# GpSimd normalises chunks 1 to 3 of the feed-forward stages, and chunk 1 is turned in k-tile seven

### Which function is being tuned?

```python
def _layernorm(x, axis=-1, eps=1e-05):
    m = jnp.mean(x, axis=axis, keepdims=True)
    v = jnp.var(x, axis=axis, keepdims=True)
    return (x - m) / jnp.sqrt(v + eps)

def _moe_forward(x, w_router, wg, wu, wd, wg_s, wu_s, wd_s):   # 8 experts, top 2, inner width 176
    xf = x.reshape(-1, h)
    scores = jax.nn.softmax(xf @ w_router.T, axis=-1)
    topk_w, topk_idx = jax.lax.top_k(scores, K)
    topk_w = topk_w / (topk_w.sum(axis=-1, keepdims=True) + 1e-20)
    cw = (jax.nn.one_hot(topk_idx, E, dtype=xf.dtype) * topk_w[..., None]).sum(axis=1)
    g = jnp.einsum('th,ehi->tei', xf, wg)
    u = jnp.einsum('th,ehi->tei', xf, wu)
    eo = jnp.einsum('tei,eih->teh', jax.nn.silu(g) * u, wd)
    y = jnp.einsum('te,teh->th', cw, eo)
    y = y + jax.nn.silu(xf @ wg_s) * (xf @ wu_s) @ wd_s

x = x + _L0_attn_a_ref(_layernorm(x), ...)
x = x + _L0_ffn_ref(_layernorm(x), ...)
x = x + _L0_attn_b_ref(_layernorm(x), ...)
x = x + _L0_ffn_ref(_layernorm(x), ...)
```

### What does the change do?

In both feed-forward stages GpSimd computes the normalised rows of chunks 1, 2 and 3, in k-tile four of chunk 0 and k-tile ten of chunks 0 and 1; Vector keeps chunk 0. A new semaphore, `deviation_ready`, counts finished deviations. Vector's deviation for tiles 4 to 15 comes behind the product of k-tile two, where before it came, with the normalisation, behind that of k-tile one. TensorE turns chunk 1 in k-tile seven of chunk 0 instead of four, and what follows for chunk 1 on ScalarE and Vector comes later by one to three k-tiles, and its expert weights on GpSimd move to k-tile zero of chunk 1. In three other places, the first norm, the start of attention's norm in the last chunk of the first feed-forward, and the norm of the last chunk after it, the Newton steps that stood apart between other instructions now follow each other directly.

```diff
             pool.wait_ge(ones_ready, 1)
+            link = Chain(pool, pool_done)
...
                 nc.gpsimd.tensor_tensor(F[3][:, hs], F[3][:, hs], F[4][:, hs], ALU.mult).then_inc(SA["cn"], 1)
-            link = Chain(pool, pool_done)
             def expert_weights(R, G, c):
...
             def feed_forward(f):
-                R, G = SR[f], SE[f]
+                N, R, G = NF[f], SR[f], SE[f]
+                def normal(c):
+                    pool.wait_ge(N["turned"], c)
+                    pool.wait_ge(deviation_ready, 3 if f == 0 else 8)
+                    for t in range(CT):
+                        n = c * CT + t
+                        last = nc.gpsimd.tensor_scalar(xn[0][:, t * P:(t + 1) * P], X[:, n * P:(n + 1) * P],
+                                                       mv[:, n:n + 1, 0], rs[:, n:n + 1], ALU.subtract, ALU.mult)
+                    last.then_inc(N["xn"], 1)
...
                             expert_weights(R, G, 0)
-                        if k == (12 if c == 0 else 8) and c < CHUNKS - 1:
+                        if k == 4 and c == 0:
+                            normal(1)
+                        if k == 10 and c < CHUNKS - 2:
+                            normal(c + 2)
+                        if k == 0 and c == 1:
+                            expert_weights(R, G, 1)
+                        if k == 8 and 0 < c < CHUNKS - 1:
                             expert_weights(R, G, c + 1)
                 for c in range(CHUNKS):
...
-            def reciprocal_deviation(first, end):
-                guess_deviation(first, end)
-                for _ in range(NEWTON):
-                    newton_step(first, end)
-            def guess_deviation(first, end):
-                ts = slice(first, end)
+            def means(first, end):
                 for t in range(first, end):
...
                 link(last)
+            def deviations(first, end):
+                ts = slice(first, end)
                 link(nc.vector.tensor_scalar(ve[:, ts], mv[:, ts, 1], LN_EPS, None, ALU.add))
...
                                              ALU.mult, ALU.add))
-            def newton_step(first, end):
-                ts = slice(first, end)
-                link(nc.vector.tensor_tensor(nt[:, ts], rs[:, ts], rs[:, ts], ALU.mult))
-                link(nc.vector.scalar_tensor_tensor(nt[:, ts], nt[:, ts], -0.5, ve[:, ts], ALU.mult, ALU.mult))
-                link(nc.vector.scalar_tensor_tensor(rs[:, ts], nt[:, ts], 1.5, rs[:, ts], ALU.add, ALU.mult))
+                for n in range(NEWTON):
+                    link(nc.vector.tensor_tensor(nt[:, ts], rs[:, ts], rs[:, ts], ALU.mult))
+                    link(nc.vector.scalar_tensor_tensor(nt[:, ts], nt[:, ts], -0.5, ve[:, ts], ALU.mult, ALU.mult))
+                    last = nc.vector.scalar_tensor_tensor(rs[:, ts], nt[:, ts], 1.5, rs[:, ts], ALU.add, ALU.mult)
+                    if n < NEWTON - 1:
+                        link(last)
+                last.then_inc(deviation_ready, 1)
...
             scale_step(0)
-            guess_deviation(0, TILES)
+            means(0, TILES)
+            deviations(0, TILES)
             keep_step(0, 1)
-            for n in range(NEWTON):
-                newton_step(0, TILES)
-                if n == 0:
-                    keep_step(0, 2)
+            keep_step(0, 2)
...
             nc.vector.tensor_tensor(ssc[:, 0:1], cols[:, 0:1], cols[:, 4:5], ALU.add).then_inc(cols_ready, 1)
+            dve.wait_ge(deviation_ready, 1)
             for c in range(CHUNKS):
...
-                def normal_chunk(c):
-                    if c > 0:
-                        dve.wait_ge(N["turned"], c)
-                    normal(N, c, xn[0])
                 def low_turned(c):
...
                                 tile_statistics(2 * CT, TILES)
-                                reciprocal_deviation(CT, TILES)
-                                normal_chunk(1)
-                        if k == (5 if c == 0 else 1) and not last:
+                                means(CT, TILES)
+                            if k == 2:
+                                deviations(CT, TILES)
+                        if k == (8 if c == 0 else 1) and not last:
                             low_turned(c + 1)
-                        if k == (8 if c == 0 else 4) and not last:
+                        if k == (9 if c == 0 else 4) and not last:
                             sorted_logits(c + 1)
-                        if k == (9 if c == 0 else 5) and not last:
+                        if k == (10 if c == 0 else 5) and not last:
                             best_experts(c + 1)
-                        if k == (10 if c == 0 else 6) and not last:
+                        if k == (11 if c == 0 else 6) and not last:
                             masks(c + 1)
-                        if k == (11 if c == 0 else 7) and not last:
+                        if k == (12 if c == 0 else 7) and not last:
                             best_weights(c + 1)
-                        if k == (12 if c == 0 else 11) and c < CHUNKS - 2:
-                            normal_chunk(c + 2)
                         if k == (9 if last else 10) and c > 0:
...
-                normal_chunk(0)
+                dve.wait_ge(deviation_ready, 2 if f == 0 else 7)
+                normal(N, 0, xn[0])
                 ready(1)
...
                 if k == 2:
-                    guess_deviation(0, 2 * CT)
-                if 2 <= k < 2 + NEWTON:
-                    newton_step(0, 2 * CT)
+                    means(0, 2 * CT)
+                    deviations(0, 2 * CT)
                 if k in (5, 6):
+                    dve.wait_ge(deviation_ready, 4)
                     normal(NB, k - 5, xnb[k - 5])
...
                     tile_statistics(2 * CT, 3 * CT)
+                    means(2 * CT, 3 * CT)
+                    deviations(2 * CT, 3 * CT)
                 if k == 12:
-                    reciprocal_deviation(2 * CT, 3 * CT)
+                    dve.wait_ge(deviation_ready, 5)
                     normal(NB, 2, xnb[2])
...
             tile_statistics(0, CT)
-            reciprocal_deviation(0, CT)
+            means(0, CT)
+            deviations(0, CT)
             feed_forward(0, mixed, start_of_attention)
...
             tile_statistics(3 * CT, TILES)
-            guess_deviation(3 * CT, TILES)
+            means(3 * CT, TILES)
+            deviations(3 * CT, TILES)
             low(NB, 2, attention_turn_bank(2))
...
             rotate(0)
-            for _ in range(NEWTON):
-                newton_step(3 * CT, TILES)
+            dve.wait_ge(deviation_ready, 6)
             normal(NB, 3, xnb[3])
...
                 if isinstance(m, int) and m == NH - 1:
-                    reciprocal_deviation(0, CT)
+                    means(0, CT)
+                    deviations(0, CT)
...
                             high_part(n - 1)
-                        if k == (4 if c == 0 else 0) and not last:
+                        if k == (7 if c == 0 else 0) and not last:
                             high_turned(c + 1)
-                        if k == (6 if c == 0 else 2) and not last:
+                        if k == (8 if c == 0 else 2) and not last:
                             float_turned(c + 1)
-                        if k == (9 if c == 0 else 5) and not last:
+                        if k == (10 if c == 0 else 5) and not last:
                             exponentials(c + 1)
...
                             down(n - LAG)
-                        if k == (4 if c == 0 else 0) and not last:
+                        if k == (7 if c == 0 else 0) and not last:
                             turn_chunk(c + 1)
-                        if k == (7 if c == 0 else 3) and not last:
+                        if k == (9 if c == 0 else 3) and not last:
                             logits(c + 1)
```

More of the change, by code:

```diff
@@ L36 @@
 LAG = 3
+MAGIC = 0x5F3759DF
+NEWTON = 3
 LN_EPS = 1e-5
@@ L42 @@
 TINY = 1e-30
-MAGIC = 0x5F3759DF
 RING = 4
-NEWTON = 3
 class Chain:
@@ L160, in build @@
         ones_ready = sem("ones_ready")
+        deviation_ready = sem("deviation_ready")
         w_hi, w_lo = sem("w_hi"), sem("w_lo")
```

### What does the profiler show before the change?

How to read it: one execution, slowest core, us unless ns; L and a number is a source line. 1 busy time by engine, 2 the same in 40 slices (tenths; PEclk the granted TensorE clock), 3 DMA queues, 4 the chain that set the end, 5 groups by cost and what they waited for, 6 DMA issues and landing times.

```text
span 681.2 us, 11864 instructions
## 1 busy us (share of the span) xinstructions
PE 588.6 (86%) x3194; PEld 504.8 (74%) x3194; DVE 546.7 (80%) x1333; ACT 449.9 (66%) x1096; POOL 356.0 (52%) x414
## 2 busy tenths in 40 slices
PE   2743635898999888899999999999999789899996
PEld 2532434677888676799999999999999567688885
DVE  5979897875857889798899989898888687676754
ACT  2363601564665542999999999999999447465653
POOL 1456171454657446765656556565654025565664
PEclk9985667897999999999999999999999889799999
DMA  8000001000000000000000000000000000000001
GB/s 266 2 0 0 1 0 31 1 0 1 0 2 1 0 1 0 1 0 0 0 0 0 0 0 0 0 0 1 0 1 1 1 0 1 0 1 16 16 1 31
DMA packets 6783, 6.49 MB, mean 10 GB/s; under 512 B 1248, under 2 KB 5600, under 8 KB 6752
## 3 DMA queue, kind: packets, MB, share of 16 engines
q1 hardware_dynamic: 6752, 6.12, 2.9%
HBM read 5.07 MB, written 1.05 MB: 9 GB/s over the span
## 4 chain that ended last, share of the span: by engine, by line
PE 70%; DVE 20%; issue 4%; ACT 3%; POOL 2%; DMA 1%; POOLq 0%; SPq 0%; DVEq 0%; ACTq 0%
PE PS L1298 16%; PE PS L186 14%; PE PS L187 14%; PE PS L188 13%; PE PS L1318 8%; DVE FW L454 3%; DVE DIAG L472 1%; DVE stats L424 1%; PE PS L1152 1%; POOL HL L359 1%; PE PS L1146 1%; DMA X<-x 1%; DVE F L728 1%; DVE nt L448 1%; DVE nt L447 1%
## 5 line engine op out<-in xcount | busy, mean ns | idle before, releaser
L359 POOL TENSOR_TENSOR HL<-F,HH 128x512 fp32r<-128x512 f32 x104 | 134.6, 1296 | 132.7 <-ACT HH L977 132.5
L402 POOL TENSOR_TENSOR F<-F,rz 128x256 f32<-128x256 f32 x128 | 78.9, 617 | 101.9 <-DVE rz L846 101.3
L1298 PE MATMUL PS<-F,FW 128*128 (+1 forms) x512 | 131.3, 380 | 0.1
L1048 ACT ACTIVATE F<-PS,nmax 128x256 f32<-128x256 f32 x256 | 120.5, 483 | 3.0 <-DVE nmax L855 3.0
L850 DVE TENSOR_TENSOR HL<-PS,HH 128x512 fp32r<-128x512 f32 x128 | 88.4, 691 | 22.6 <-ACT HH L1043 21.1
L971 ACT ACTIVATE F<-PS 128x512 f32<-128x512 f32 x104 | 62.2, 598 | 66.2 <-PE PS L188 65.0
L728 DVE TENSOR_TENSOR F<-F,PS 128x512 f32<-128x512 f32 x88 | 60.3, 685 | 45.7 <-ACT F L971 34.4
L186 PE MATMUL PS<-HH,VH 128*128 128x256 f32 x256 | 95.7, 374 | 0.2 <-DVE HL L850 0.2
L1298 PEld LDWEIGHTS PS<-F,FW 128*128 128x128 f32 x512 | 87.6, 190 | 7.2 <-issue 0.4
L732 DVE TENSOR_TENSOR F<-F,PS 128x512 f32<-128x512 f32 x104 | 71.4, 687 | 21.2 <-PE PS L188 18.2
L855 DVE TENSOR_REDUCE nmax<-PS 128x2 f32<-128x512 f32 x128 | 87.1, 681 | 0.1
(11 more groups left out here) (189 smaller groups left out, 1255.1 us busy)
## 6 DMA issues: line engine op xcount, KB each, us to landing
out<-X SPq DMA_DIRECT2D x4, 256.0 KB, 2.3
FW<-w_gate SPq DMA_DIRECT2D x1, 832.0 KB, 5.8
FW<-w_up SPq DMA_DIRECT2D x1, 832.0 KB, 7.4
FW<-w_down SPq DMA_DIRECT2D x1, 832.0 KB, 9.0
FW<-rope SPq DMA_DIRECT2D x1, 512.0 KB, 3.4
WQ<-w_qkv SPq DMA_DIRECT2D x1, 320.0 KB, 5.3
WS<-w_ssm SPq DMA_DIRECT2D x1, 256.0 KB, 5.7
WN<-w_in_out SPq DMA_DIRECT2D x1, 128.0 KB, 2.1
```

Of the source, the lines that this page charges most:

```text
L359: nc.gpsimd.tensor_tensor(HL[n % 5][:, :], HF[n % 4][:, :], HH[n % 5][:, :].bitcast(F32), ALU.subtract).then_inc(G["lo"], 1)
L402: nc.gpsimd.tensor_tensor(PN[k][:, T:2 * T], PN[k][:, T:2 * T], rz[k][:, 1:2].broadcast_to([P, T]), ALU.mult).then_inc(SH["pn"], 1)
L1048: last = nc.scalar.activation(PN[k][:, i * T:(i + 1) * T], score_bank(k)[:, i * T:(i + 1) * T], ACT.Exp, bias=nmax[k][:, i:i + 1], accum_o ...
L1298: last = nc.tensor.matmul(score_bank(k)[:, i * T:(i + 1) * T], QP[k][:, i * P:(i + 1) * P], KF[:, bass.ts(x // HEADS, T)], start=True, sto ...
```

### What were the times without the change?

| | |
|---|---|
| median of three runs | 683.31 us |
| the profiled execution's own time | 683.05 us |
| its span | 681.2 us |
| mean granted TensorE clock | 0.931 |
| PE busy | 588.6 us (86%), 3194 instructions |
| DVE busy | 546.7 us (80%), 1333 instructions |
| ACT busy | 449.9 us (66%), 1096 instructions |
| POOL busy | 356.0 us (52%), 414 instructions |

### What was expected?

TensorE was taken to bound both feed-forward stages. From 683.3 us, less 12.2 at chunk 2 and 2 at chunk 1, plus 0.7 at the start and 2 for late low parts, came 672 us, range 666.5 to 680.

### Did it help?

| | before | after |
|---|---|---|
| median | 682.63 us (6 runs) | 687.74 us (6 runs) |
| the profiled execution's own time | 683.05 us | 688.10 us |
| its span | 681.2 us | 686.3 us |
| PE busy | 588.6 us | 588.3 us |
| POOL busy | 356.0 us | 373.7 us |

A forecast was written before the change was run, and what follows sets the result against it.

The forecast's parts named there:

- joining the steps before the attention stage: Last chunk of the first feed-forward: Newton steps run directly after each other; about 1 us either way.
- The win at chunk 2: Before chunk 2's turn, both stages: TensorE's stop and the half-clock stretch behind it go; 6.1 us per stage, 12 in two.
- four slow transposes: Behind the stop before chunk 2's turn: four transposes at half clock cost 0.6 us more, part of the 6.1.
- GpSimd's normalisation: Feed-forward chunks: 1.3 to 2 us per chunk on GpSimd, within what it has to spare in two k-tiles.
- a turn of chunk 1 that comes three k-tiles later: Chunk 0: turn waits until k-tile seven, TensorE still waits in pieces for products two to four; wins 1 us per stage.
- late low parts: Both feed-forward stages: low parts delayed by GpSimd's normalisation may cost 1 us per stage.
- The start: At the kernel's start: Newton steps no longer fill the 0.89 us wait for the squaring; 0.7 us lost.
- The rival that I named: Six normalisations: over 5 us each on GpSimd, TensorE stops, clock drops, 687 us; slower by over 0.5% had 0.07.

### Why was the prediction wrong?

Here "product" is Vector's product of a k-tile, and "low part" is what GpSimd makes from it for TensorE's down product. I predicted 672 us, 666.5 to 680; the changed kernel took 687.74 us.

**The main cause of the measured outcome.** The change also moves Vector's steps for the norm ahead of attention, in the last chunk of the first feed-forward: the three Newton steps of chunks 0 and 1 now follow each other behind product two, and the deviation of chunk 2 comes behind product ten instead of twelve. This costs 6.5 us there (28.3 us against 21.8 from the down product of k-tile two to that of k-tile twelve), more than the whole 5.1 us by which the median rose. With these steps put back and everything else of the change kept, the kernel took 681.93 us, 0.998 of the kernel before (0.9949 to 1.0012), where the whole change has 1.0078 (1.0042 to 1.0114). With these steps moved alone, in the kernel before, it took 691.62 us, 1.0128 of it (1.0085 to 1.017).

**The step that failed first.** The prediction said that "joining the steps before the attention stage moves about 1 us either way". I counted Vector's work there, which is the same, and not its deadline. The deviation of chunk 2 is 3.6 us of small serial instructions (246.91 to 250.56 in the trace after). Behind product twelve, no product of the feed-forward comes after it. Behind product ten, it holds back products eleven and twelve; TensorE stood 3.32 us for a low part at 254.02, and its granted clock went to half. The diff shows this move, from k-tile twelve to ten, and I read it as a mere joining. Putting it back alone took the kernel from 1.0078 to 1.002 of before (0.9991 to 1.005), and the chunk from 28.3 to 24.3 us. Of these 4.0 us, 2.7 come behind product ten; the other 1.2 come at k-tile five, where both kernels run the same instructions and the clock was at half for 6.5 us instead of 3.4. The joined Newton steps cost 2.7 us: products were bunched, GpSimd ran three low parts in a row (3.90 us), and Vector's normalisation among them took 2.67 us instead of 1.11. With both moved alone, in the kernel before, the chunk lost 2.6 us up to k-tile ten and 2.7 behind it.

**The win at chunk 2 was right in mechanism and size, and what it costs elsewhere was left out.** I expected 6.1 us per stage from TensorE no longer standing 3.2 us for Vector's normalisation and then running at half clock. With GpSimd on chunks 2 and 3 as the only change to the kernel before, the way from k-tile ten of chunk 0 into chunk 1 won 5.9 and 6.1 us. (One term within the 6.1, 0.6 us for four slow transposes, is 0.46 by their rows, 1.12 against 0.66.) But 1.88 us of waiting for a low part behind GpSimd's 3.18 us stood just ahead of it, 0.85 us were lost at k-tile ten of chunk 1, and the kernel took 681.43 us, ratio 0.9967 (0.9939 to 0.9995). In the changed kernel that stop is gone too, in both stages, and the same way won 4.4 and 4.5 us. Most of the difference stands in a new wait of 1.29 us for the expert weights, which GpSimd now makes a k-tile later, in chunk 1; no run puts that back alone.

**GpSimd's normalisation was mis-sized.** I estimated 1.3 to 2 us for a chunk, by the columns of a two-input instruction; it took 3.14 us, 0.79 us for 128 columns. Chunk 0 was to win 1 us per stage, from a turn of chunk 1 that comes three k-tiles later, and lost 3.7 and 2.0 us. In the kernel with attention's steps put back, where the loss is 3.7 and 3.6 us, giving chunk 1 to Vector again took it to 1.4 and 1.0 us, and the kernel to 679.76 us, 0.9937 of the kernel before (0.9912 to 0.9962). So GpSimd's 3.14 us, with the low parts queued behind them, cost 0.9 us where the clock stayed full with both engines, 2.3 us where it fell with both and 2.5 us where it fell only with GpSimd. The rest, 1.0 to 1.4 us, I put down to the serial deviation behind product two, which three waits of 1.0, 1.1 and 1.0 us follow; no run moves it alone. In that chunk, one 2.5 us stop was traded for four waits of 1.0, 1.1, 1.0 and 2.0 us. The half clock for 3.4 us behind the old stop, which the prediction did not count, went in the second stage and came back later in the first (140.2 to 143.6). For late low parts I had 1 us per stage; k-tile ten of chunk 1 alone measured 0.9 us, which fits, but it is beside the loss in chunk 0.

**The start.** I expected 0.7 us from Newton steps that no longer fill a wait for the squaring. The first down product came 0.09 us later, so this term was put too high.

**The sum.** Of the 5.05 us by which the last down product is late: 0.1 at the start, +3.7 and +2.0 in chunk 0, -4.4 and -4.5 on the way into chunk 1, +0.9 and +0.9 at k-tile ten of chunk 1, +6.5 ahead of attention (rounded). Without that last term the trace would end 1.4 us before that of the kernel before, and the kernel with both steps put back is level with it, at 0.998. So that term alone turned a level time into a loss, and chunk 0 with the smaller win at chunk 2 kept it from the 1.6% that I predicted. The rival that I named, a GpSimd that needs over 5 us and makes six normalisations cost until the time is 687 us, gives about the right time by luck and for the wrong reason: with all six in place and attention's steps put back, there was no loss.

The Trainium skill, in "GPSIMD Engine Reference", section 4.1 "Engine selection", calls single-input elementwise work on GpSimd "roughly line-rate". The traces don't bear this out for a subtract and multiply with two scalars per partition: 3.14 us for four pieces of 128 columns, against 1.11 us on Vector and 1.29 us for GpSimd's own two-input low part of 512 columns.

### What carries over to other kernels?

Cost a moved instruction by its deadline and not by its length: for each block of small serial steps, ask which product or store behind it in the same engine's order is waited for next, and how much slack that one has. Read a diff for every place that it touches; here the few lines away from its subject cost 6.5 us, and all the rest together won 1.4. An operation without a row on the engine that is to run it has to be given a range that reaches two or three times the nearest row, and every instruction that queues behind it has to be followed.

### What did the runs show of the hardware?

Vector's normalisation and GpSimd's low part keep each other waiting. Vector's four pieces took 1.11 us undisturbed, 2.15 and 2.67 us among low parts; a low part took 1.44 us instead of 1.29 where Vector went first. Single 128x4 and 128x12 steps took 1.12 to 1.29 us instead of 0.17 when a low part ran; so in the trace after:

```profile
128.99 1.29 DVE L457 SCALAR_TENSOR_TENSOR nt<-nt,ve 128x12 f32<-128x12 f32 x1
...
128.99 1.27 POOL L368 TENSOR_TENSOR HL<-F,HH 128x512 fp32r<-128x512 f32 x1 [2.20 <-ACT HH L987]
```

At the same distance of 0.81 us between the two, one trace had Vector go first, another GpSimd. The Trainium skill, in "GPSIMD Engine Reference", section 1 "Specifications", says that the two share their SBUF interfaces, with contention for Vector's 2-port modes and its instructions with two SBUF inputs. The step shown, which has two inputs in SBUF, agrees, with 1.29 us; in which mode the normalisation ran, no run here shows.

TensorE's granted clock can add to such a wait. In the last chunk of stage 1 it stayed at full (2.4 GHz) over a wait of 1.72 us before and 1.58 us with the steps put back, and fell to half (1.2 GHz) with waits of 2.23, 2.25, 2.25 and 2.62 us in the four kernels that were slower there; matmuls then came every 0.43 us instead of every 0.23. The length of the wait does not set the price: behind waits of 2.23 and 2.25 us, with the same instructions around them, the clock was at half for 6.5 us in one trace and 3.4 us in another, and the first lost 1.2 us more.
